# A decoder layer with a second pair of rotation buffers, evictions moved to ScalarE and another layout of the top-k search

**Profiler page.** How to read it: one execution, slowest core, us unless ns; L and a number is a source line. 1 busy time by engine, 2 the same in 40 slices (tenths; PEclk the granted TensorE clock), 3 DMA queues, 4 the chain that set the end, 5 groups by cost and what they waited for, 6 DMA issues and landing times. The chain is left out here.

```text
span 1314.1 us, 22048 instructions
## 1 busy us (share of the span) xinstructions
PE 1137.6 (87%) x7592; PEld 677.8 (52%) x7592; DVE 1011.7 (77%) x2733; ACT 685.4 (52%) x1363; POOL 511.2 (39%) x712
## 2 busy tenths in 40 slices
PE   5589999999999999999999999999984116999994
PEld 2454555545555554444545454544333005988984
DVE  6588888888887889898989898988833884676651
ACT  6035555554545656666666666666760103566551
POOL 5556475574755443223232332411021013444432
PEclk9669999999998999999999999999997556999997
DMA  5551542534416435152524333243012303644422
GB/s 170 112 114 31 117 105 58 114 80 100 114 50 146 118 94 114 50 113 65 114 86 109 91 87 98 73 93 79 2 49 85 113 5 100 172 105 111 109 25 24
DMA packets 90480, 118.06 MB, mean 90 GB/s; under 512 B 13089, under 2 KB 60257, under 8 KB 90242
## 3 DMA queue, kind: packets, MB, share of 16 engines
q1 hardware_dynamic: 84226, 108.12, 32.2%
q0 software_dynamic: 6144, 8.52, 3.9%
HBM read 48.76 MB, written 16.91 MB: 50 GB/s over the span
## 5 line engine op out<-in xcount | busy, mean ns | idle before, releaser
L748 ACT ACTIVATE probs<-ps_st 128x512 f32<-128x512 f32 (+3 forms) x1024 | 476.3, 518 | 339.7 <-PE ps_st L589 335.7
L609 PE MATMUL ps_p<-kst,qst 63*128 63x512 f32 (+3 forms) x1024 | 384.1, 434 | 16.7 <-DVE mx L836 11.6
L589 PE MATMUL ps_st<-qst,kst 64*128 64x512 f32 (+3 forms) x1024 | 359.1, 418 | 8.6 <-ACT probs L748 7.5
L834 DVE TENSOR_REDUCE mx<-ps_p 128x1 f32<-128x512 f32 x512 | 322.3, 680 | 13.2 <-PE ps_p L609 11.8
L589 PEld LDWEIGHTS ps_st<-qst,kst 64*128 64x128 f32 x1024 | 164.8, 186 | 259.5 <-ACT probs L748 201.1
L570 PE MATMUL ps_o<-probs,vals 128*32 128x512 f32 (+3 forms) x2048 | 232.9, 527 | 13.8 <-POOL probs L480 13.8
L836 DVE CUSTOM_DVE_ANT_0 ps_p<-ps_p,tri 128x128 f32<-128x128 f32 (+3 forms) x512 | 237.6, 514 | 8.2 <-PE ps_p L609 7.1
L609 PEld LDWEIGHTS ps_p<-kst,qst 63*128 63x128 f32 x1024 | 171.5, 188 | 45.4 <-DVE mx L836 19.7
L427 POOL TENSOR_SCALAR lnw<-mv 128x4 f32<-128x4 f32 x24 | 4.8, 198 | 347.5 <-DVE mv L820 347.5
L480 POOL TENSOR_SCALAR_AFFINE_SELECT probs<-probs 128x512 f32<-128x512 f32 x128 | 79.2, 634 | 87.9 <-ACT probs L748 87.5
L1199 PE MATMUL moe_ps_y<-moe_w,moe_hid_h 128*128 128x256 f32 x512 | 94.6, 283 | 0.0
(11 more groups left out here) (204 smaller groups left out, 1872.0 us busy)
## 6 DMA issues: line engine op xcount, KB each, us to landing
qst<-qk_h SPq DMA_DIRECT2D x64, 256.0 KB, 4.7
kst<-qk_h SPq DMA_DIRECT2D x64, 256.0 KB, 5.0
qst<-qk_l SPq DMA_DIRECT2D x32, 256.0 KB, 5.5
kst<-qk_l SPq DMA_DIRECT2D x32, 256.0 KB, 5.1
moe_w1r<-in_w_dram SPq DMA_DIRECT2D x8, 1024.0 KB, 5.6
moe_w2r<-in_w_dram SPq DMA_DIRECT2D x8, 1024.0 KB, 8.9
xin<-in_x_dram SPq DMA_DIRECT2D x8, 512.0 KB, 4.5
xres<-in_x_dram SPq DMA_DIRECT2D x8, 512.0 KB, 3.9
```

The source lines that it names most:

```text
L589: last = nc.tensor.matmul(out, kst[rows, t % 2, pair, kt * P:(kt + 1) * P], qst[rows, t % 2, pair, lo:S], start=True, stop=not masked)
L609: last = nc.tensor.matmul(ps_p1[:, i % 3, 0:keys], qst[rows, t % 2, pair, qt * P:(qt + 1) * P], kst[rows, t % 2, pair, 0:keys], start=True ...
L748: nc.scalar.activation(probs[:, kt, j, 0:n], ps_st[:, i % 2, 0:n], ACT.Exp, scale=float(DH) ** -0.5).then_inc(exp_done, 1)
L834: nc.vector.tensor_reduce(mx[:, g % 2, at:at + 1], bank, AX.X, ALU.max).then_inc(max_done, 1)
```

**Starting point.**

- time, median of three: 1317.51 us
- span of the profiled execution: 1314.1 us
- busy share of the span: PE, DVE, ACT, POOL: 87%, 77%, 52%, 39%
- busy in 560 to 700 us (cross turns), of 140 us: PE, DVE, ACT, POOL: 137.94, 125.02, 90.45, 39.67 us
- busy in 40 to 70 us (start), of 30 us: PE, DVE, ACT, POOL: 18.29, 18.62, 1.19, 14.64 us
- granted TensorE clock in 40 to 70, 100 to 300, 560 to 700, 1030 to 1060 us: 0.73, 1.00, 1.00, 0.50
- evictions of `ps_o` by ScalarE (one per group) in 600 to 900 us: 20
- count of a search step, `moe_cnt` L1294, mean of one: 420 ns
- read of the accumulator after a combined operation, `mx`, mean of one: 139 ns
- normalization of batch 1 by GpSimd: 24.66 to 31.38 us
- transfer of the first list of ids, `moe_ids`, and what passed between it and the gather: 2.04 us, 0.88 us

**Reference program.**

```python
# x, ctx: [8, 512, 256]; 16 heads of 16
x = x + self_attn(layernorm(x))         # causal; q and k partly rotated (rope), latent size 64
x = x + cross_attn(layernorm(x), ctx)   # q,k,v with biases; mask on keys; softmax; @ w_o.T + b_o
xf = layernorm(x).reshape(-1, 256)      # 4096 tokens
scores = softmax(xf @ router_w + router_b)       # [4096, 8]
G, idx = top_k(scores.T, 512)                    # the 512 best tokens of each of 8 experts
h1 = relu(einsum('ekh,ehf->ekf', xf[idx], w1) + b1)   # 256 -> 1024
eo = einsum('ekf,efh->ekh', h1, w2) + b2              # 1024 -> 256
y = zeros_like(xf).at[idx].add(eo * G[..., None])
x = x + y.reshape(x.shape)
```

**Change tried.** Start: the normalization of batch 1 (`ln`, 1) is moved 30 units later in the list, behind the rotations of batch 0; three of the first six rotations that GpSimd takes part in use a second pair of buffers, which lies in `ocomp`, the output's tile. The key mask's small product goes to another PSUM tile, and the statistics of batch 1 are taken early by VectorE.

Cross turns: three kinds of evictions go from VectorE to ScalarE: the projection of q (GpSimd then multiplies by `some_key`), the values (their bias is left out and folded once, through `w_o`, into `bo`), and the two transposes of the normalized result (`xt3`). Waits on evictions follow whichever engine does them.

Mixture: the scores are turned, so that a partition holds one expert's scores of 256 tokens (16 partitions per expert); a search step compares and counts in one instruction against a scalar per partition, with the steps written out instead of a hardware loop. Ranks come from scans along the free axis. The ids are spread over partitions by a product and two small VectorE instructions instead of the DMA. VectorE splits the first expert's weights only once its first gathers are issued, the second pair of parts after the tokens, and TensorE waits for the second pair only at its third hidden tile.

```diff
...
 def high_first(s):
-    return s[0] in ("xt", "ot") or (s[0] == "qk" and is_cross(s[1]) and s[2] == 1)
+    return s[0] in ("xt", "ot") or (s[0] == "qk" and is_cross(s[1]) and s[2] == 1) or by_scalar(s)
+def by_scalar(s):
+    return s[0] == "xt3" or (s[0] in ("qk", "v") and is_cross(s[1]) and (s[0] == "v" or s[2] == 0))
...
         put(far - SPAN + 14, "xload", t)
-        put(far + (-34 if t == 1 else 10), "ln", t)
+        put(far - 4 if t == 1 else far + 10, "ln", t)
...
+        rope2 = ocomp[:, :, :].rearrange("p (a b) c -> p a (b c)", a=2)
         mask_ones = xres[:, :, :].rearrange("p a c -> p (a c)").bitcast(BF16).rearrange("p (a c) -> p a c", a=TT)
...
+        def rope_of(s):
+            return rope2 if PO[s] in (1, 3, 5) else rope
...
                     elif pooled(s):
                         t, side, r = s[1:]
-                        pool.wait_ge(m_free, M[s] + 1)
+                        if is_cross(t):
+                            pool.wait_ge(h_done, HI[s] + 1)
+                        else:
+                            evicted(pool, s)
                         if t > 0:
                             pool.wait_ge(stacked, 16 * STACK_DMAS * t)
                         src = rope[:, r, :]
                         if not is_cross(t):
-                            src = rope[:, 0, :]
-                            link(nc.gpsimd.tensor_tensor(out=rope[:, 1, :], in0=rope[:, 1, :], in1=sinb, op=ALU.mult))
-                            link(nc.gpsimd.tensor_tensor(out=src, in0=src, in1=rope[:, 1, :], op=ALU.add))
+                            src, turn = (rope_of(s)[:, i, :] for i in range(2))
+                            link(nc.gpsimd.tensor_tensor(out=turn, in0=turn, in1=sinb, op=ALU.mult))
+                            link(nc.gpsimd.tensor_tensor(out=src, in0=src, in1=turn, op=ALU.add))
+                        else:
+                            link(nc.gpsimd.tensor_tensor(out=src, in0=src, in1=some_key[:, :], op=ALU.mult))
                         split(qk_h[:, side, r, :], qk_l[:, side, r, :], src, q_pool)
...
                                          src_h, src_l, slice(tt * P, (tt + 1) * P), True)
+                    elif kind == "bo":
+                        pe.wait_ge(w_raw, 64)
+                        pe.wait_ge(bv_spread, 1)
+                        for k in range(KT):
+                            last = nc.tensor.matmul(bank[:, 0:C], bv_wide[:, k, :], wo_raw[:, k * C:(k + 1) * C],
+                                                    start=(k == 0), stop=(k == KT - 1))
...
                         nc.scalar.activation(ot_h[:, s[2], :], bank, ACT.Copy).then_inc(h_done, 1)
+                    elif kind == "xt3":
+                        t, k = s[1:]
+                        if t > B:
+                            act.wait_ge(m_ready, M[("lg", t - 1, 1)] + 1)
+                        elif k == 0:
+                            act.wait_ge(m_ready, M[("bo",)] + 1)
+                            act.wait_ge(w_ready, 3)
+                        nc.scalar.activation(xnt[:, k, :], bank, ACT.Copy).then_inc(h_done, 1)
+                    elif kind == "v":
+                        t = s[1]
+                        act.wait_ge(pv_done, GROUPS * (t - 1))
+                        for i in range(2):
+                            out = vals[:, t % 2, 2 * s[2] + i, 0:H * VW].rearrange("p (h e) -> p h e", e=VW)[:, :, 0:DH]
+                            last = nc.scalar.activation(out, bank[:, i * C:(i + 1) * C].rearrange("p (h d) -> p h d", h=H), ACT.Copy)
+                        last.then_inc(h_done, 1)
+                    elif kind == "qk" and s[2] == 0:
+                        t, side, r = s[1:]
+                        act.wait_ge(q_pool, PO[s] - 1)
+                        nc.scalar.activation(rope[:, r, :], bank, ACT.Identity, bias=bqk[:, side, r:r + 1]).then_inc(h_done, 1)
                     else:
                         t, side, r = s[1:]
...
                                 dve.wait_ge(rope_loaded, 16)
-                            if PO[s] > 0:
-                                dve.wait_ge(q_pool, PO[s])
-                            nc.vector.tensor_tensor(out=rope[:, 0, :], in0=bank, in1=cosb, op=ALU.mult)
-                            nc.vector.stream_shuffle(rope[:, 1, :], bank, [i ^ 8 for i in range(32)]).then_inc(m_free, 1)
-                        elif side == 0:
-                            dve.wait_ge(q_pool, PO[s] - 1)
-                            nc.vector.scalar_tensor_tensor(out=rope[:, r, :], in0=bank, scalar=bqk[:, side, r:r + 1],
-                                                           in1=some_key[:, :], op0=ALU.add, op1=ALU.mult).then_inc(m_free, 1)
+                            if PO[s] > 1:
+                                dve.wait_ge(q_pool, PO[s] if PO[s] > 5 else PO[s] - 1)
+                            a, b = (rope_of(s)[:, i, :] for i in range(2))
+                            nc.vector.tensor_tensor(out=a, in0=bank, in1=cosb, op=ALU.mult)
+                            nc.vector.stream_shuffle(b, bank, [i ^ 8 for i in range(32)]).then_inc(m_free, 1)
                         else:
                             nc.vector.scalar_tensor_tensor(out=qk_l[:, side, r, :], in0=bank, scalar=bqk[:, side, r:r + 1],
                                                            in1=qk_h[:, side, r, :].bitcast(F32), op0=ALU.add,
...
                             src = bank[:, i * C:(i + 1) * C].rearrange("p (h d) -> p h d", h=H)
-                            if is_cross(t):
-                                last = nc.vector.tensor_tensor(out=out, in0=src, in1=bv[:, :].rearrange("p (h d) -> p h d", h=H), op=ALU.add)
-                            else:
-                                last = nc.vector.tensor_copy(out, src)
+                            last = nc.vector.tensor_copy(out, src)
                         last.then_inc(m_free, 1)
-                    elif kind == "xt3":
-                        nc.vector.tensor_copy(xnt[:, s[2], :], bank).then_inc(m_free, 1)
+                    elif kind == "bo":
+                        nc.vector.tensor_tensor(out=bo[:, :], in0=bank[:, 0:C], in1=bo[:, :], op=ALU.add).then_inc(m_free, 1)
                     elif kind == "lg":
                         at = (s[1] - B) * TT + 2 * s[2]
                         nc.vector.tensor_tensor(out=logits[:, at:at + 2, :], in0=bank[:, 0:2 * E_N].rearrange("p (t e) -> p t e", e=E_N),
...
-            listed(0)
-            listed(1)
             for e in range(2, E_N):
                 weights(e)
-                listed(e)
...
                 q = e % 2
-                pool.wait_ge(ids_moved, 16 * (e + 1))
...
             pool.wait_ge(scores_stored, 16)
             gather(0)
+            pool.sem_inc(gathers_begun, 1)
...
                 pe.wait_ge(gathered[q], 16 * CT * (e // 2 + 1))
                 if k == 0:
-                    pe.wait_ge(id_ready, min(e + 2, E_N))
+                    pe.wait_ge(ids_ready, min(e + 2, E_N))
                 if e > 0:
...
+                pe.wait_ge(w_low, 4 * e + 2)
                 pe.wait_ge(t_free, KT * (e + 1))
                 for ft in range(FT):
                     hidden(e, ft)
+                    if ft == 2:
+                        pe.wait_ge(w_low, 4 * e + 4)
                     if ft >= 2:
                         result(e, ft - 2)
                     if e + 2 < E_N and ft == 2:
...
                                     op=ALU.mult).then_inc(scored, 1)
-            dve.wait_ge(scored, 1)
+            nc.vector.memset(cand[:, :], 1 << (BITS - 1))
+            dve.wait_ge(score_turned, 1)
+            link(nc.vector.tensor_copy(score[:, :, :], ps_a[:, 0, 0:2 * P].rearrange("p (h k) -> p h k", h=2)))
+            for k in range(BITS):
+                bit = 1 << (BITS - 1 - k)
+                with nc.allow_low_precision("counts up to 256 are exact"):
+                    nc.vector.tensor_scalar(out=ge[:, :, :], in0=score[:, :, :], scalar1=cand[:, 0:1].bitcast(F32), scalar2=0.0,
+                                            op0=ALU.is_ge, op1=ALU.add, accum_out=cnt[:, :]).then_inc(cnt_ready, 1)
+                link(nc.vector.tensor_scalar(out=thr[:, :], in0=cand[:, :], scalar1=bit, scalar2=bit >> 1,
+                                             op0=ALU.bitwise_xor, op1=ALU.bitwise_or))
+                dve.wait_ge(cnt_sum, k + 1)
+                link(nc.vector.tensor_scalar(out=won[:, :], in0=ps_h[:, 0, 0:1], scalar1=float(CAP), scalar2=float(bit),
+                                             op0=ALU.is_ge, op1=ALU.mult))
+                link(nc.vector.tensor_tensor(out=cand[:, :], in0=thr[:, :], in1=won[:, :], op=ALU.bitwise_or))
+            limit = cand[:, 0:1].bitcast(F32)
+            with nc.allow_low_precision("counts up to 128 are exact"):
+                for i, (flags, op) in enumerate(((above, ALU.is_gt), (tied, ALU.is_equal))):
+                    for h in range(2):
```

(122 more changed lines are left out.)

145 lines of the change are left out of this document (66 added, 79 removed).

**Predicted.** The prediction took VectorE, not TensorE, to set the pace of the cross batches. It summed 24 us (cross batches) + 19 (search) + 7 (start) = 50 us, from 1317.5 to 1267.5 us, and predicted 1268 us, range 1250 to 1292.

**Outcome.** Run time went down by 1.7%.

| | before | after |
|---|---|---|
| time, median of four runs each | 1317.83 us | 1294.77 us |
| span of the profiled execution | 1314.1 us | 1293.7 us |

The ratio is 0.9828 (95% interval 0.9811 to 0.9845): 23 us faster, where 50 us were forecast, with a range of 1250 to 1292 us.

A forecast was written before the change was run, and what follows sets the result against it.

The forecast's parts named there:

- The direction: Whole kernel: faster by over 0.2% at 0.95, within 0.2% at 0.02, slower by over 0.2% at 0.03.
- the sum for the search: Mixture of experts, from search steps to first gathers: together 19 us saved.
- The 30 steps: Search: comparison and count become one instruction, 0.4 us saved 30 times, 12 us, and 1 us for the loop's turns.
- The ids without a DMA: Mixture: ids reach the gather without the transfer of about 3 us, 2 us saved.
- Gathering: First expert: one gather took 5.07 us where its neighbours took about 1; 4 us saved.
- The ranks: Mixture: ranks cost the same as before.
- My reason for the slow gather: First expert: the 5.07 us gather ran beside VectorE's splitting of weights, which now waits; 4 us saved.
- The step that failed: Cross batches: VectorE sets the pace; 4.5 us per batch taken from it, at most 36 us back, about 24 counted on.
- The start: Before the first full groups: they can begin 5 to 9 us earlier, counted as 7 us.
- four waits of 1.5 us and part of the normalization: Start: GpSimd's rotation waits for the single buffer pair and batch 1's normalization of some 6.7 us, behind the 7 us.

**Why the prediction was wrong.**

**The direction was right, and so was the sum for the search, this by misses that cancelled.** The main cause of the 23 us is the mixture of experts: put alone into the old kernel, its new search, ids and order of work took 18.0 us off (1298.8 against 1316.8 us), where I had said 19. The parts, from the traces before and after:

- The 30 steps gave 12.0 us of the 13 forecast. Comparison and count became shorter by 0.4 us, as forecast, but the rest of a step grew from 0.6 to 0.7 us. A step takes 1.23 us in place of some 1.56, 9.9 us in all; leaving out the turns of the loop gave 2.1 us and not 1.
- The ids without a DMA, forecast at 2 us, cost more than they gave. From the finished list to the first gather it is 1.94 us and was 2.95, 1.0 us won. But the product that spreads the ids now also stands among TensorE's work inside the experts, which prepare the later lists: experts two to six take 25.3 us each in place of 24.8, 2.6 us lost. The forecast had put that cost at nothing.
- Gathering gave 7.1 us and not 4: the slow gather, 5.07 us, fell to 1.01, and the last rows landed 2.93 us after the gather that brings them began, and not 6.03.
- The ranks, forecast at no change, gave 1.2 us, and the softmax with the turning of the scores cost 0.6 us.

My reason for the slow gather, VectorE splitting weights beside it, is not shown. The two did coincide in the old trace: the gather ran from 1081.48 to 1086.55 us and VectorE split weights from 1081.10 to 1085.7 us. But in the new trace a gather at 1070.14 us took 0.95 us while VectorE split weights from 1069.00 to 1071.40 us. What made it slow stays open.

**The step that failed is that VectorE sets the pace of the cross batches (the eight turns of cross attention)**, worth 24 of the 50 us forecast. TensorE's work set it for the most part. I had read it from VectorE's waiting only 5 us of 300 for a score product, and had set TensorE's 98% aside because spans of queued matmuls overlap. With the evictions moved, by the rows 4.5 us per batch taken from VectorE, a cross batch went only from 62.30 to 61.65 us, and VectorE's wait for products rose from 5.0 to 26.6 us of 300. In whole kernels the move is worth some 3 us: with the three evictions alone put back on VectorE the changed kernel took 1297.9 us against 1294.8 and 1294.3 us in two sets of runs, with intervals that overlap. The counter-test: leaving out a third of TensorE's projection products in the cross batches, and nothing of VectorE's, took 23.8 us off the old kernel (62.30 to 59.69 us per batch) and 24.4 us off the new one (61.65 to 59.05). ScalarE was 64% busy in the old trace (192.44 of 300 us; I had said 63%), and its added evictions are not what held the new kernel back, since the cut gave as much there.

The old trace had two warnings. First, TensorE waited for VectorE's maxima only 0.7 us of 300, and 3.9 us for another result of VectorE; behind an engine that sets the pace it would have to wait. Second, VectorE was idle 36 us of 300, and much of that were in-order waits for ScalarE: 12.9 us for the high part of k and 6.2 us for that of the output. These are the lines, for 600 to 900 us of the kernel before: first PE, PEld, DVE, ACT and POOL busy, granted clock, DMA share and GB/s; then who waited for whom, us in total, times, longest.

```profile
600.00:900.00 300.00, 295.11 (x1872) 147.24 (x1875) 264.22 (x520) 192.44 (x359) 85.64 (x150) 1.00 0.37 91
```

```profile
PE ps_p L609 <- DVE mx L834: 0.7, 4, 0.2
DVE qk_l L878 <- ACT qk_h L766: 12.9, 10, 1.3
DVE ot_l L847 <- ACT ot_h L762: 6.2, 10, 0.9
```

My reading is that VectorE made up for these waits while products lay ready in the banks, and so hardly ever waited for one; no run of its own shows this. The two engines are close, though: with its products cut, TensorE's wait for maxima rose from 0.7 to 4.1 us of 300, and of the 3.7 us cut per batch only 2.6 us came back.

The trace before the change has six products of 512 columns in 1.39 us, 232 ns each with their weight loads, at a granted clock of 1.00, while the mean of their spans is 0.41 us. The spans do overlap by nearly half, but this does not mean that half of the busy time is free. The Trainium skill (TensorE: Matmul & The Clock Gate, Back-to-back issue gap) gives N/2.4 + 2.5 ns for an isolated matmul, about 216 ns at N=512 columns, and about 131 ns for each in a sustained stream with weight loads. The stream in this trace lies by the first figure and not by the second.

**The start was over-counted: 7 us forecast, and little of it was left.** The changed start is the later normalization of batch 1 and the second pair of rotation buffers. The first copy of `ps_o` came 2.3 us earlier in the profiled run and 4.6 us earlier in another run of the same kernel. At the end of the seventh self batch the two stood at 456.05 and 451.27 us, against 454.77 before: the lead was lost in one and mostly kept in the other. Over all traces, the four kernels with the changed start had the first copy at 91.8 to 96.9 us and the three with the old start at 98.8 to 99.7 us; at the end of the seventh self batch they stood at 451.3 to 456.1 and at 453.3 to 454.8 us, and the means were only 0.7 us apart. With everything changed but the evictions, the kernel took 1297.9 us, 0.9 us less than with the mixture alone. I had added up four waits of 1.5 us and part of the normalization, and left out that TensorE needs batch 1 normalized soon after: it waited 5.8 us for it, and the first rotation of batch 1 began no earlier (54.46 against 54.18 us). With batch 1 normalized early again, the first copy came at 98.60 us, later than in all four traces with the late place. So the later place is what makes the first copy early; the second pair of buffers alone (98.60 against 99.20 us) shows nothing beyond what traces with the old start differ.

Part of the start's gain may have gone with the clock granted to TensorE. From 60 to 80 us it was 0.50, the low level throughout, in the profiled run after the change, and 0.59 before; the earliest first copy, 91.84 us, belongs to a trace with 0.64 there. The self batches took 53.0 to 53.1 us each in the undisturbed places of all traces. In the profiled run after the change two stretches of 20 us were granted 0.83 in place of 1.00 (120 to 140 and 240 to 260 us) and the fourth self batch took 55.2 us. In another run of this kernel these stretches had 1.00; there the dip to 0.83 came at 340 to 360 us, and the sixth self batch took 55.4 us. The stretch from the first copy to the end of the seventh self batch took 353.6 to 355.6 us in the three traces with the old start and 356.7 to 360.9 us in the four with the changed start, so the loss is not the chance of one trace. Why it comes with the changed start these runs don't show.

**What to carry to other kernels.**

An engine that rarely waits for its main operand need not set the pace: TensorE hardly waited for this one (0.7 us of 300 for its maxima, 3.9 us for the rest), and an engine that sets the pace is waited for. Before counting on its relief, add up all its idle time and look at who waits for it. If two engines are both nearly full (here 98% and 88% busy), price the relief of one by what the other allows, here 0.65 us per batch of 4.5 taken off. In a serial chain with one small step repeated, as in a search by bits, durations from rows priced the two instructions that were merged well (0.4 us per step). Work moved from a DMA to TensorE has a price wherever TensorE is full: 0.5 us in each of five experts.

**What the runs showed of the hardware.**

- VectorE and GpSimd slow each other. In the kernel after, the product of two fp32 tensors of 128 x 512 in SBUF took VectorE 0.75 us and the sum after it, of the same size, 1.67 us, beside GpSimd's sum of that size. Timelines of VectorE and of GpSimd:

```profile
28.92 0.75 DVE L919 TENSOR_TENSOR xres<-xres,late 128x512 f32<-128x512 f32 x1
29.71 1.67 DVE L920 TENSOR_TENSOR xres<-xres 128x512 f32<-128x512 f32 x1
```

```profile
27.83 1.30 POOL L499 TENSOR_TENSOR rope<-rope,late 128x512 f32<-128x512 f32 x1 [10.28 <-DVE rope L932]
29.20 1.62 POOL L500 TENSOR_TENSOR rope<-rope 128x512 f32<-128x512 f32 x1
```

  VectorE's sum (29.71 to 31.38 us) lies over GpSimd's (29.20 to 30.82 us) for 1.1 us, its product for less. In the kernel before, the same sum of VectorE began at 27.79 us, when GpSimd was at the small operations of its normalization, and took 0.69 us. Moving the rotation of batch 0 forward put it beside VectorE's own half of the rotation. This may be one more reason why the start gained less than the waits promised; no run separates it. The Trainium skill (GPSIMD Engine Reference, Specifications) says that GpSimd's SBUF interfaces are shared with VectorE, with contention for VectorE instructions that have two SBUF inputs; these rows agree.
- The cross batches repeat to within 0.03 us in a trace (62.30, 62.33, 62.30, 62.32 us before the change), while the same kernel's runs on one chip spread over 8 us, 1290.16 to 1298.33 us, with mean granted clocks of 0.943 and 0.935. Over the six runs the time falls as the granted clock rises, roughly, and the spread is larger than what the start or the evictions bring.
- A comparison with a scalar per partition over 128 x 256 fp32, with its sum, took 0.48 us for the main instruction and 0.09 us to read the accumulator, 0.50 us in the chain together; the count of the same size alone was 0.42 us.
